# Thirty-eight filler matmuls between the items of a two-layer attention and MoE kernel

## The chip, the cores and the metric

The kernel runs on one Trainium2 chip, on all 8 of its NeuronCores. Each core works alone on two of the 16 sequences; there is no exchange between cores. The time is the device time of the slowest core, in microseconds (us). Engines are called PE (TensorE matmul), PEld (TensorE weight load), DVE (VectorE), ACT (ScalarE), POOL (GpSimd) and SP (SyncE), as in the profile.

## What is computed

The input is x of shape (16, 512, 128) in float32; d = 128, 16 heads of 8. Two layers are computed, each with an attention branch and a feed-forward branch over the same normalised input:

```python
x  = L0_attn_x
xn = layernorm(x)
x  = x + L0_attn(xn) + L0_ffn(xn)
xn = layernorm(x)
x  = x + L1_attn(xn) + L1_ffn(xn)
```

- L0_attn: layer norm with gamma and beta, q, k, v projections, causal softmax attention with a relative bias per head (clipped at distance 128), output projection, plus its input.
- L0_ffn: an RMS norm, attention with a key and value latent of width 64 and rotary positions, causal, then an RMS norm and a top-1 mixture of 4 experts of width 512.
- L1_attn: a log map of the tokens, full (not causal) softmax attention whose queries are scaled by a small two-layer network with tanh, output projection, a projection back.
- L1_ffn: a router over 32 experts of width 64 (top 4 of 8 groups, top 8 experts), gated SiLU experts and one shared expert.

So each sequence has three attentions (called a = 0, 1, 2 in the kernel) and two mixtures. The change touches none of this.

## The kernel before, in words

Each core holds two sequences ("batches" b = 0 and 1). The whole work is cut into items such as `("zT", b)` (transposes of the normalised tokens), `("qk0", b)` (a projection), `("mx", b, u, qt, heads)` (scores whose row maximum is taken by DVE), `("st", b, u, g, pair, s)` (scores again, transposed, for the exponential), `("pv", ...)` (probabilities times values), `("fin", ...)` (transposes of a finished quad of heads), `("mrow", b, u)` (transpose of the row maxima), `("moe0", b, n)`, `("down0", b, n)`, `("moe1", b, n)`, `("down1", b, n)` (the mixtures).

The order of all items is written out by hand in `TURNS` (line 94). Each letter takes the next item of one of four streams (c = chain, d = down projections, m = row maxima, s = scores, p = values), a small letter for batch 0, a capital for batch 1. `both_batches` turns it into `ORDER`, and every engine's program is a loop over `ORDER` that does its own part of each item: PE's loop is at line 636, ACT's at 860, DVE's and POOL's further down. Every engine works through its part strictly in this order. Between engines there are only semaphores.

PSUM has 8 banks. Three pairs of banks ("slots" 0 to 2) go round among the items of `PAIR_KINDS`; bank 7 is slot 3. It holds the accumulator `ACC` of a mixture while one is under way; outside these stretches the items of `SINGLE_KINDS` (latT, v1, mrow, fin, woT and others) use it. `bank_places` (line 151) walks through `ORDER` and gives each item its slot and the number of uses of that slot before it. PE's `claim` waits on the semaphore of the slot (`free0` to `free3`) until the readers of the item before have increased it to twice that number.

For a row maximum, PE writes up to 1024 columns of scores into a slot (matmul at line 570, with the bias or the causal mask added by small matmuls of 64 columns at line 584), and DVE reduces them (line 1124) and frees the slot. For a score tile, PE writes a slot (line 597), in attention 0 DVE adds the near bias in place (line 1141), ACT takes the exponential (line 939) and frees the slot, and PE multiplies with the values (line 623). When all row maxima of half an attention are there, DVE splits them (lines 1132, 1133), PE transposes them (line 694, item mrow), ACT copies the row (line 926), and a DMA puts it into the stacks.

At the start, PE runs ten matmuls of the identity with itself, and after the transposes of batch 0 three more (`WARMING = 10, 3`, line 194). They write the first 128 columns of bank 7 and nothing reads them:

```python
            def warm(n):
                for _ in range(n):
                    nc.tensor.matmul(ACC[:, 0:128], ident[:], ident[:], start=True, stop=True)

            warm(WARMING[0])
```

In float32 each such matmul stands as two MATMUL records (line 632) in the trace. The first moe0 item (line 743) is the 245th of 668 items; up to there the work consists of the first projections, the row maxima and the attentions 0 and most of 1.

Of the kernel before, what the change touches and what calls it, by code (L numbers as in the profile page):

```python
# [32 lines left out]
UNITS = [(0, 0), (1, 0), (1, 1), (0, 1), (2, 0), (2, 1)]  # L33
# [16 lines left out]
def keys_of(a, qt):  # L50
    return T if a == 2 else 128 * (qt + 1)
# [4 lines left out]
def max_items(u):  # L56

    a = UNITS[u][0]
    out = []
    for first in (0, 4):  # L60
        for qt in (3, 0, 2, 1):
            heads = T // keys_of(a, qt)
            if heads < 4:
                out += [("mx", u, qt, tuple(range(hl, hl + 2 * heads, 2))) for hl in range(first, first + 4, 2 * heads)]
            elif first == 0:
                out += [("mx", u, qt, (0, 2, 4, 6))]
    return out


def score_items(u):  # L70

    return [("st", u, g, pair, s) for g in range(2) for s in range(len(steps_of(UNITS[u][0]))) for pair in range(2)]


def value_items(u):
# [6 lines left out]
CHAIN = [(kind,) for kind in ("ln xn zT qk0 v0 latln q1 latn q1hi latT k1 k1hi v1".split())]  # L82
# [3 lines left out]
CHAIN += [("moe1", HT), ("glu", HT), ("topk",), ("v2",), ("combT",)]  # L86
CHAIN += [(kind, n) for n in range(HT) for kind in ("moe1", "glu", "comb")] + [("y1",), ("woT", 2), ("wo", 2)]
DOWN = [("down0", n) for n in range(HT // 2)] + [("down1", n) for n in (HT, *range(HT))]
STREAMS = dict(c=CHAIN, d=DOWN, m=sum((max_items(u) + [("mrow", u)] for u in range(len(UNITS))), []),
               s=sum((score_items(u) for u in range(len(UNITS))), []),  # L90
               p=sum((value_items(u) for u in range(len(UNITS))), []))


TURNS = (
    "ccccCcCccCcCCmcmmCcmCmmccmMCmcmMMCmMCMmMCmMCmMMMssMmsmsmmpmsspsMmmMpmspMMMpmMmCMsMMssMmMsMppSSSpSSPS"
    "PsmsPmsmsMmpsmsmSpSpSSPSPpsSPsmmPmspssmPMspSMpmSSpSMMmPSmSPmsMPsMsMspsmsmpSMSPpMmSpSPSSmPsmMPssPMsps"
    "mMsMpMMpSpSMcMSScmmMmPSSPMScMPScmSSPPSScssPPcsspPcssdMCcCpMMpssdcCpdCssdcCMppsscSSpdcSdSpcdCcdcccPPS"
    "ScDCCcDSSSPDCccCcccDCPcDSSPcDSPPCPCCDDCCcCmCcccmCCCdcCCcccccCcccccccddcccmmdCdCmmdcccccmcCcCcmddmmmc"
    "dcccccCccccccdCdmmcmdccccccMMdccCMdMMcdccmCddCMMcCMDDcCCCCCCmCDCMCMCCmCDmmmDCMCCCCmsDDsMDsMspMMCCCCC"
    "CCCmsCpDsMsDsmMpmsmpmsDpsmCspsmspmsCCCCCCCCsMpMDSMpMSSDmSPSCMSPpSMPSmSDSmPSmCCCCCCCCPSPMSMSCPmMSMSMP"  # L100
    "sMPMssDMspsMspsMspssPpMssppssspspSSpSSPSSPSpSPSSPcSPSPSScPSPSDPDPCCC"
)


def both_batches():

    rest = {(b, name): iter(steps) for b in range(BATCHES) for name, steps in STREAMS.items()}
    order = []
    for turn in TURNS:
        b = int(turn.isupper())  # L110
        step = next(rest[b, turn.lower()])
        order.append((step[0], b) + step[1:])
    assert len(order) == BATCHES * sum(len(steps) for steps in STREAMS.values())
    return order
# [6 lines left out]
PAIRS = 3  # L121
# [29 lines left out]
def bank_places():  # L151

    places, uses, recent, mixtures, before_mixture = {}, [0] * (PAIRS + 1), list(range(PAIRS)), 0, {}
    for item in ORDER:
        if item[0] == "down0" and item[2] == 0 or item[0] == "down1" and item[2] == HT:
            mixtures += 1
            before_mixture[item[1:2] + (item[0] == "down1",)] = uses[PAIRS]
        elif item[0] in ("y0", "y1"):
            mixtures -= 1
        if item in FULL:  # L160
            slot = PAIRS if item[0] in SINGLE_KINDS and not mixtures else recent[0]
            if slot < PAIRS:
                recent.remove(slot)
                recent.append(slot)
            places[item] = (slot, uses[slot])
            uses[slot] += 1
    return places, before_mixture


PLACES, BEFORE_MIXTURE = bank_places()  # L170


def quad_of(b, u, g):
# [18 lines left out]

SPARES = 4
WARMING = 10, 3

STORED = 16 * 2 * 3
LOADED = 16 * 4
# [72 lines left out]
def layers_kernel(nc, x, out, w0, w1, w1k, w2, m0_up, m0_down, m0_b2, m0_gate, m1_gate_w, m1_up_w, m1_down_w,  # L270
# [5 lines left out]
    with ctx:  # L276
# [47 lines left out]
        sem = {n: ctx.enter_context(nc.semaphore(n)) for n in SHARED_EVENTS}  # L324
# [85 lines left out]
        def _(sp):  # L410
# [45 lines left out]
            def load_weights(b, n):  # L456

                turn = WEIGHTED["comb", b, n]
                if turn >= PLACES_OF_WEIGHTS:

                    _, before, tile = list(WEIGHTED)[turn - PLACES_OF_WEIGHTS]
                    sp.wait_ge(ev[before]["weighted"], tile + 1)
                place = turn % PLACES_OF_WEIGHTS
                for half in range(2):
                    row = weights_out[b, 2 * n + half].unsqueeze(0).broadcast_to((64, T))
                    sp.dma_start(weights[64 * half:64 * half + 64, place], row).then_inc(sem[f"weights{place}"], 16)
# [57 lines left out]
        def _(pe):  # L524
# [4 lines left out]
            def claim(key):  # L529
                slot, uses = PLACES[key]  # L530
                if uses:
                    pe.wait_ge(sem[f"free{slot}"], 2 * uses)
                return place_of(key)[0]
# [96 lines left out]
# [6 lines that stand above are left out]
            for item in ORDER:  # L636
                kind, b = item[0], item[1]
                m, e = mem[b], ev[b]
                if kind == "zT":
                    r = claim(item)  # L640
                    transposes(PS[:, r, :], m.za, given=e["za"]).then_inc(e["zaT"], 1)
                    transposes(PS[:, r + 1, :], m.zb, given=e["zb"]).then_inc(sem["full"], 1)
                    if b == 0:
                        warm(WARMING[1])
                elif kind == "qk0":
# [33 lines left out]
                elif kind == "mx":  # L679
                    u = item[2]  # L680
# [8 lines left out]
                elif kind == "mrow":  # L689
                    u = item[2]  # L690
# [6 lines left out]
                elif kind == "st":  # L697
                    u = item[2]
# [36 lines left out]
                elif kind == "moe0":  # L735
                    n = item[2]
# [11 lines left out]
                elif kind == "down0":  # L748
                    n = item[2]
# [54 lines left out]
                elif kind == "moe1":  # L804
                    n = item[2]
# [4 lines left out]
                elif kind == "down1":  # L810
                    n = item[2]
# [11 lines left out]
        def _(act):  # L823
# [36 lines left out]
            for item in ORDER:  # L860
# [66 lines left out]
                elif kind == "st":  # L927
                    a = UNITS[item[2]][0]
                    n, w = TILES[item], step_width(a, item[5])
                    if n >= 4:  # L930
                        act.wait_ge(sem[f"probs_used{n % 4}"], n // 4)
                    elif n == 0:

                        for _, staged in STAGED_IN_PROBS:
                            act.wait_ge(ev[staged]["scr_w"], STORED)
# [372 lines left out]
        def _(pool):  # L1308
# [48 lines left out]
            for item in ORDER:  # L1357
# [77 lines left out]
                elif kind == "st" and UNITS[item[2]][0] == 1:  # L1435

                    tile = probs[:, TILES[item] % 4]
                    freed(pool, item)
                    for _, c in steps_of(1)[item[5]]:
                        last = pool.affine_select(tile[:, :, c:c + 128], tile[:, :, c:c + 128], [[0, 2], [1, 128]],  # L1440
                                                  ALU.is_ge, 0.0, base=0, channel_multiplier=-1)
                    last.then_inc(sem["masked"], 1)
                elif kind == "qk2":
                    freed(pool, item)
                    parts(e, k3, 1, 0, m.rk)
                    pool.wait_ge(e["hi"], 6)
                    step(pool.tensor_tensor(m.qf, m.qf, q3[:, 0, :], ALU.subtract))
                    parts(e, q3, 1, 2, m.qf)
                elif kind == "comb":

                    n = item[2]
                    hidden = m.hid1[silu_place(n) % HIDDEN]
                    freed(pool, ("moe1", b, n))
                    turn = WEIGHTED[item]
                    place = turn % PLACES_OF_WEIGHTS
                    pool.wait_ge(sem[f"weights{place}"], 32 * (turn // PLACES_OF_WEIGHTS + 1))
                    pool.tensor_tensor(hidden, hidden, weights[:, place], ALU.mult).then_inc(e["weighted"], 1)  # L1457
                elif kind == "wo" and item[2] == 2:

                    pool.wait_ge(e["ssq"], 2)  # L1460
                    step(add(S[9], S[6], 1.0))
                    sum_power(S[9], S[9], 1e-6, 0.5).then_inc(e["rstd"], 1)
# [77 lines left out]
```

## Time and profile before

| what | value |
|---|---|
| time of the kernel, median of 3 runs | 491.23 us (489.77 to 492.81) |
| the profiled execution, span of its slowest core | 486.7 us (core 4; core 0 has 486.6) |
| spans of the 8 cores in it | 480.4 to 486.7 us |
| PE busy, core 0 | 432.9 us, 89% of the span |
| DVE busy, core 0 | 331.4 us, 68% |
| ACT busy, core 0 | 264.1 us, 54% |
| POOL busy, core 0 | 137.7 us, 28% |

The span runs from the first to the last instruction of a core. The runs' times are device times and hold what lies around the span as well; the median is 4.5 us above the profiled execution's longest span, and no device time of the profiled execution itself is listed beside it. The page of the profile was made from core 0; the rows by stretch further below are of core 4 unless they name another core. Busy times of PE overlap for matmuls that run beside each other, so a full window of PE is not PE at its peak.

### The profile page before, as it was taken

Reading aid. Unit: us, or ns where it says so; the run is one execution under the profiler, and the core shown is the slowest. Engines: PE = TensorE matmul, PEld = TensorE weight load, DVE = VectorE, ACT = ScalarE, POOL = GpSimd, SP = SyncE. Lnnn points to the kernel's source line nnn. Section 1 sums busy time; section 2 is a strip of 40 time slices with the busy share of each in tenths; the row PEclk is TensorE's granted clock in tenths of the full one; section 3 lists DMA queues with packets and bytes.
Section 4 is the critical chain, followed back from the end, with each engine's and each line's share of the span. In section 5 each row is a group of like instructions: output and inputs, shape, how many; then the busy total and the mean of one; then the engine's idle time right before and its main releaser. Section 6 shows DMA issues by size and latency. Waiting matters only on the chain.

```text
span 486.6 us, 8482 instructions; the slowest of 8 cores (480.4 to 486.7 us)
## 1 busy us (share of the span) xinstructions
PE 432.9 (89%) x3082; PEld 185.9 (38%) x3082; DVE 331.4 (68%) x597; ACT 264.1 (54%) x386; POOL 137.7 (28%) x224
## 2 busy tenths in 40 slices
PE   6698868588989899999999979999999999989992
PEld 5355533333444543544444344334333323222121
DVE  3898598978787875663646367778778676676132
ACT  4653233267877775545254436412222787879972
POOL 4366550002243350200220423464343213030011
PEclk9976558879999999999999988999999999999998
DMA  7765529720503000000000451766152100000000
GB/s 197 265 195 165 163 84 289 265 68 3 121 15 67 4 1 1 2 3 0 0 1 0 134 127 57 200 205 150 34 170 84 64 4 1 2 1 2 2 22 22
DMA packets 30512, 38.81 MB, mean 80 GB/s; under 512 B 3516, under 2 KB 24896, under 8 KB 29568
## 3 DMA queue, kind: packets, MB, share of 16 engines
q1 hardware_dynamic: 29416, 37.76, 27.1%
q10 hardware_dynamic: 1056, 0.52, 0.4%
q8 instruction: 24, 0.39, 0.3%
q14 instruction: 16, 0.13, 0.1%
HBM read 27.98 MB, written 10.09 MB: 78 GB/s over the span
## 4 chain that ended last, share of the span: by engine, by line
PE 46%; issue 7%; ACT 6%; DVE 5%; POOL 3%; POOLq 0%; DVEq 0%; ACTq 0%
PE PS L623 7%; PE PS L743 5%; PE PS L819 5%; PE PS L808 4%; PE PS L756 4%; PE PS L597 4%; PE PS L809 4%; ACT probs L939 3%; PE PS L570 3%; PE PS L554 2%; DVE nmax L1124 2%; PE PS L710 1%; PE PS L549 1%; PE PS L777 1%; PE PS L745 1%
## 5 line engine op out<-in xcount | busy, mean ns | idle before, releaser
L1124 DVE TENSOR_REDUCE nmax<-PS 128x2 f32<-128x1024 f32 (+3 forms) x152 | 171.7, 1162 | 30.7 <-PE PS L584 16.6
L939 ACT ACTIVATE probs<-PS 128x1024 f32<-128x1024 f32 (+1 forms) x160 | 142.9, 940 | 56.0 <-DVE PS L1141 38.4
L570 PE MATMUL PS<-kst,qst 48*128 48x512 bf16 (+3 forms) x384 | 64.6, 356 | 14.6 <-ACT probs L939 7.6
L597 PE MATMUL PS<-qst,kst 50*128 50x512 bf16 (+3 forms) x384 | 55.9, 342 | 7.7 <-ACT probs L939 3.5
L623 PE MATMUL PS<-probs,vb 128*9 128x512 f32 (+3 forms) x512 | 55.2, 514 | 2.6 <-ACT probs L939 1.5
L1440 POOL TENSOR_SCALAR_AFFINE_SELECT probs<-probs 128x256 f32<-128x256 f32 x64 | 25.2, 407 | 83.3 <-ACT probs L939 82.7
L1141 DVE TENSOR_TENSOR PS<-PS,biasT 128x512 f32<-128x512 f32 x64 | 36.6, 623 | 11.7 <-PE PS L597 11.5
L1329 POOL TENSOR_TENSOR st<-st,const 128x4 f32<-128x4 f32 x34 | 23.6, 704 | 73.8 <-ACT zb L952 49.1
L570 PEld LDWEIGHTS PS<-kst,qst 48*128 48x128 bf16 x384 | 19.7, 98 | 54.8 <-issue 16.7
L597 PEld LDWEIGHTS PS<-qst,kst 50*128 50x128 bf16 x384 | 15.7, 95 | 57.5 <-ACT probs L939 19.9
L1457 POOL TENSOR_TENSOR t<-t,biasT 128x512 f32<-128x512 f32 x22 | 27.8, 1267 | 32.7 <-DVE t L1305 25.5
L1022 ACT ACTIVATE t<-PS 128x512 f32<-128x512 f32 x24 | 14.3, 597 | 41.7 <-PE PS L809 39.3
L808 PE MATMUL PS<-zaT,gw 128*128 128x512 f32 x64 | 33.8, 610 | 0.2
L809 PE MATMUL PS<-zaT,uw 128*128 128x512 f32 x64 | 32.7, 592 | 0.0
L743 PE MATMUL PS<-zaT,up 128*128 128x512 f32 x64 | 30.5, 599 | 0.0
L1457 POOL TENSOR_TENSOR rq<-rq,biasT 128x512 f32<-128x512 f32 x10 | 12.7, 1266 | 52.6 <-DVE rq L1305 52.6
L1305 DVE TENSOR_TENSOR t<-t,PS 128x512 f32<-128x512 f32 x24 | 16.4, 686 | 13.4 <-ACT t L1022 12.7
L623 PE MATMUL PS<-probs,va 128*9 128x512 f32 (+3 forms) x256 | 23.5, 472 | 2.0 <-ACT probs L939 1.5
L819 PE MATMUL PS<-t,dw 128*128 128x512 f32 x44 | 23.5, 623 | 0.0
L584 PE MATMUL PS<-identb,biasR 64*128 64x64 bf16 x448 | 19.8, 208 | 0.0
L584 PEld LDWEIGHTS PS<-identb,biasR 64*128 64x128 bf16 x448 | 17.2, 107 | 5.6 <-issue 2.9
L809 PEld LDWEIGHTS PS<-zaT,uw 128*128 128x128 f32 x64 | 12.2, 190 | 15.3 <-issue 15.3
(256 smaller groups left out, 597.6 us busy)
## 6 DMA issues: line engine op xcount, KB each, us to landing
biasT<-scratch_weights SPq DMA_DIRECT2D x64, 128.0 KB, 3.4
qst<-scratch_parts SPq DMA_DIRECT2D x24, 192.0 KB, 3.5
kst<-scratch_parts SPq DMA_DIRECT2D x24, 192.0 KB, 4.5
biasT<-in_rel_t SPq DMA_DIRECT2D x2, 1024.0 KB, 11.4
scratch_parts<-q SPq DMA_DIRECT2D x5, 384.0 KB, 4.2
scratch_parts<-k SPq DMA_DIRECT2D x5, 384.0 KB, 2.5
scratch_parts<-q SPq DMA_DIRECT2D x5, 256.0 KB, 3.2
scratch_parts<-k SPq DMA_DIRECT2D x5, 256.0 KB, 2.3
```

The lines of the kernel that those rows point to most:

```text
L570: mm = nc.tensor.matmul(PS[:, place + i, c - keys:c], stack_of(m.qst, i)[:, s, hl // 2, qt * 128:(qt + 1) * 128], stack_of(m.kst, i)[:, s, ...
L584: mm = nc.tensor.matmul(PS[:, place + i, k0:k0 + 64], table, identb[rows, 64 * i:64 * i + 64], start=False, stop=(half == 1 and kt == near ...
L597: mm = nc.tensor.matmul(PS[:, ring + i, c:c + T - q0], stack_of(m.kst, i, ROWS + MAX_PARTS)[:, u % 2, hl // 2, kt * 128:(kt + 1) * 128], s ...
L623: mm = nc.tensor.matmul(PVT[32 * j:32 * j + DH + 1, q0:T], v[:, kt, 8 * hf + 4 * g + j, :], probs[:, tile, j % 2, c:c + T - q0], start=(kt ...
L743: nc.tensor.matmul(PS[:, r + i, :], up0[:, 2 * n + i, :], m.z2T, start=True, stop=False)
L808: nc.tensor.matmul(PS[:, r, :], gw, m.hT, start=True, stop=True)
L809: nc.tensor.matmul(PS[:, r + 1, :], uw, m.hT, start=True, stop=True).then_inc(sem["full"], 1)
L819: nc.tensor.matmul(ACC, lhs, m.hid1[p % HIDDEN], start=(n == HT), stop=(n == HT - 1))\
L939: act.activation(probs[:, n % 4, :, 0:w], PS[:, r:r + 2, 0:w], ACT.Exp, scale=1.0 if a == 0 else RSQ8).then_inc(free, 2)
L1124: dve.tensor_reduce(m.nmax[:, s, qt].rearrange("p (n i) -> p i n", i=2) [:, :, heads[0] // 2:heads[-1] // 2 + 1], PS[:, place:place + 2, 0 ...
L1141: last = dve.tensor_tensor(PS[:, r:r + 2, c:c + w], PS[:, r:r + 2, c:c + w], biasT[:, h:h + 2, 0:w], ALU.add)
L1457: pool.tensor_tensor(hidden, hidden, weights[:, place], ALU.mult).then_inc(e["weighted"], 1)
```

## The change

40 items `("warm", n)`, 20 for each batch, are added as a fifth stream `f`, and `TURNS` gets 40 letters f or F; with these letters taken out, it is the string of before, and all other items keep their order and their slots. At such an item PE runs one matmul of the identity with itself into bank 7 (`warm(KEPT_WARM)`, with `KEPT_WARM = 1`), but only where no mixture's accumulator is in that bank. That holds for 38 of the 40; at the other two nothing is done. Before the matmul PE waits until the last item that used bank 7 has been read (`free3`). No other engine does anything at these items, and nothing reads their output.

Where the 38 stand on PE (items counted in the order of before): 2 before zT of batch 0; 1 before q1 of batch 0; 2 between zT and qk0 of batch 1; then 7 among the first row maxima (1 before item 22, the fifth mx of batch 0; 2 before item 30, v1 of batch 0; 2 before item 35; 1 each before items 36 and 37); 9 among the first score tiles, before items 47 to 58; 12 before items 80 to 87, that is between v1 of batch 1 and mrow of batch 0, unit 1; 4 single ones before items 96, 100, 120 and 126; and 1 after the last item of all.

```diff
+FILLERS = [("warm", n) for n in range(20)]
-STREAMS = dict(c=CHAIN, d=DOWN, m=sum((max_items(u) + [("mrow", u)] for u in range(len(UNITS))), []),
+STREAMS = dict(c=CHAIN, f=FILLERS, d=DOWN, m=sum((max_items(u) + [("mrow", u)] for u in range(len(UNITS))), []),
...
 TURNS = (
-    "ccccCcCccCcCCmcmmCcmCmmccmMCmcmMMCmMCMmMCmMCmMMMssMmsmsmmpmsspsMmmMpmspMMMpmMmCMsMMssMmMsMppSSSpSSPS"
...
+    "cFFcccCcCfccCfcFCCmcmmCcmCfmmccmMCmffcmMMCFfmFMfCMmMCmMCmMfFMMssFMfmFsmFFFsmmFpmsspsMmmMpmspMMMpmMmC"
+    "FMsMFFfMfFsfsfMFFFFmMsMppSSSfpSSPfSPsmsPmsmsMmpsmsmSpSfpSSPSPfpsSPsmmPmspssmPMspSMpmSSpSMMmPSmSPmsMP"
...
 def bank_places():
...
+    idle_bank = {}
     for item in ORDER:
...
         elif item[0] in ("y0", "y1"):
             mixtures -= 1
+        elif item[0] == "warm" and not mixtures:
+            idle_bank[item] = uses[PAIRS]
...
+PLACES, BEFORE_MIXTURE, IDLE_BANK = bank_places()
...
+KEPT_WARM = 1
...
             for item in ORDER:
                 kind, b = item[0], item[1]
                 m, e = mem[b], ev[b]
-                if kind == "zT":
+                if item in IDLE_BANK:
+
+                    if IDLE_BANK[item]:
+                        pe.wait_ge(sem["free3"], 2 * IDLE_BANK[item])
+                    warm(KEPT_WARM)
+                elif kind == "zT":
```

## Rows read from the trace of the kernel before

**Rows 1.** Spans and mean granted clock, by core.
```profile
core 0: 486.6 us, clock 0.934
core 1: 482.0 us, clock 0.945
...
core 4: 486.7 us, clock 0.934
```

**Rows 2.** Granted TensorE clock in 40 slices of the span, core 0.
```profile
PEclk9976558879999999999999988999999999999998
```

**Rows 3.** Core 4 by stretch: from:to, length, busy by engine, PEclk, DMA share, GB/s.
```profile
40.00:54.00 14.00, 11.75 (x159) 9.25 (x158) 11.55 (x12) 3.78 (x6) 11.26 (x13) 0.51 0.66 193
54.00:74.00 20.00, 13.92 (x160) 5.93 (x162) 18.03 (x24) 6.80 (x9) 7.28 (x6) 0.66 0.51 148
74.00:91.00 17.00, 10.55 (x160) 5.63 (x152) 16.64 (x23) 6.01 (x8) 0.00 (x0) 0.99 0.98 310
91.00:108.00 17.00, 13.93 (x136) 4.87 (x138) 13.16 (x23) 10.47 (x15) 0.48 (x2) 0.70 0.22 59
```

**Rows 4.** Waits of DVE on core 4, in 41:56, in 54:74 and in 91:109.
```profile
DVE nmax L1124 <- PE PS L584: 2.3, 3, 0.9
...
DVE nmax L1124 <- PE PS L584: 1.8, 2, 1.1
...
DVE nmax L1124 <- PE PS L584: 2.0, 3, 1.4
DVE PS L1141 <- PE PS L597: 1.6, 2, 1.1
```

**Rows 5.** From 31 to 178 us, core 0 and then core 1, as in Rows 3.
```profile
31.00:178.00 147.00, 121.45 (x1598) 60.14 (x1598) 123.07 (x173) 84.16 (x123) 51.90 (x88) 0.84 0.39 113
...
31.00:178.00 147.00, 120.15 (x1626) 59.77 (x1627) 125.39 (x178) 85.82 (x123) 52.83 (x93) 0.88 0.39 108
```

**Rows 6.** Lines 667 (cores 0, 1) and 743 (cores 0, 1, 4): durations, first and last start.
```profile
L667 PE MATMUL PS<-ident,za x16: 272/372/447, 33.1 to 53.1; 128*64 128x128 f32 x16
...
L667 PE MATMUL PS<-ident,za x16: 272/372/447, 31.6 to 50.6; 128*64 128x128 f32 x16
...
L743 PE MATMUL PS<-zaT,up x64: 592/592/697, 182.4 to 276.6; 128*128 128x512 f32 x64
...
L743 PE MATMUL PS<-zaT,up x64: 592/592/697, 177.4 to 271.7; 128*128 128x512 f32 x64
...
L743 PE MATMUL PS<-zaT,up x64: 592/592/697, 178.7 to 273.0; 128*128 128x512 f32 x64
```

**Rows 7.** PE's timeline on core 4, first 12 us: start, length, idle before.
```profile
3.81 4.64 PE L632 MATMUL PS<-ident 128*128 128x128 f32 x20 [3.81 <-DMA ident<-in_eye]
8.62 1.21 PE L549 MATMUL PS<-ident,za 128*128 128x128 f32 x4 [0.18 <-ACT za L842]
...
10.83 0.83 PE L632 MATMUL PS<-ident 128*128 128x128 f32 x6
```

**Rows 8.** Core 4 from 42 to 56 us, as in Rows 3.
```profile
42.00:56.00 14.00, 13.10 (x160) 9.64 (x162) 11.46 (x13) 4.13 (x7) 9.34 (x11) 0.58 0.63 196
```

**Rows 9.** Core 4 in stretches of 4 us, as in Rows 3.
```profile
56.00:60.00 4.00, 2.07 (x46) 1.13 (x42) 3.52 (x4) 1.32 (x3) 3.11 (x3) 1.00 0.04 11
...
80.00:84.00 4.00, 2.65 (x50) 1.28 (x50) 3.90 (x7) 1.02 (x1) 0.00 (x0) 1.00 1.05 340
...
88.00:92.00 4.00, 1.13 (x12) 0.46 (x12) 4.00 (x5) 1.02 (x1) 0.00 (x0) 0.91 0.72 238
92.00:96.00 4.00, 2.85 (x34) 1.71 (x38) 3.54 (x7) 2.10 (x3) 0.00 (x0) 0.50 0.04 16
```

**Rows 10.** Timelines of ACT and of DVE on core 4 after v1 of batch 1.
```profile
86.11 0.60 ACT L919 ACTIVATE vb<-PS 128x512 f32<-128x512 f32 x1 [4.17 <-PE PS L554]
...
87.75 1.22 DVE L1124 TENSOR_REDUCE nmax<-PS 128x4 f32<-128x1024 f32 x1
```

**Rows 11.** Core 4 from 140 to 250 us, as in Rows 3.
```profile
140.00:250.00 110.00, 106.55 (x926) 49.07 (x923) 68.90 (x134) 63.14 (x104) 26.30 (x62) 1.00 0.04 9
```

More of the change, by code:

```diff
@@ L94 @@
 TURNS = (
-    "ccccCcCccCcCCmcmmCcmCmmccmMCmcmMMCmMCMmMCmMCmMMMssMmsmsmmpmsspsMmmMpmspMMMpmMmCMsMMssMmMsMppSSSpSSPS"
[L96 to L101, printed above, removed]
+    "cFFcccCcCfccCfcFCCmcmmCcmCfmmccmMCmffcmMMCFfmFMfCMmMCmMCmMfFMMssFMfmFsmFFFsmmFpmsspsMmmMpmspMMMpmMmC"
+    "FMsMFFfMfFsfsfMFFFFmMsMppSSSfpSSPfSPsmsPmsmsMmpsmsmSpSfpSSPSPfpsSPsmmPmspssmPMspSMpmSSpSMMmPSmSPmsMP"
+    "sMsMspsmsmpSMSPpMmSpSPSSmPsmMPssPMspsmMsMpMMpSpSMcMSScmmMmPSSPMScMPScmSSPPSScssPPcsspPcssdMCcCpMMpss"
+    "dcCpdCssfdcCMppsscSSpdcSdSpcdCcdcccPPSScDCCcDSSSPDCccCcccDCPcDSSPcDSPPCPCCDDCCcCmCcccmCCCdcCCcccccCc"
+    "ccccccddcccmmdCdCmmdcccccmcCcCcmddmmmcdcccccCccccccdCdmmcmdccccccMMdccCMdMMcdccmCddCMMcCMDDcCCCCCCmC"
+    "DCMCMCCmCDmmmDCMCCCCmsDDsMDsMspMMCCCCCCCCmsCpDsMsDsmMpmsmpmsDpsmCspsmspmsCCCCCCCCsMpMDSMpMSSDmSPSCMS"
+    "PpSMPSmSDSmPSmCCCCCCCCPSPMSMSCPmMSMSMPsMPMssDMspsfMspsMspssPpMssppssspspSSpSSPSSPSpSPSSPcSPSPSScPSPS"
+    "DPDPCCCf"
 )
@@ L166, in bank_places @@
             uses[slot] += 1
-    return places, before_mixture
-PLACES, BEFORE_MIXTURE = bank_places()
+    return places, before_mixture, idle_bank
+PLACES, BEFORE_MIXTURE, IDLE_BANK = bank_places()
 def quad_of(b, u, g):
```

## The prediction

> **What bounds the kernel now.** I read the spans and clocks of the cores first. The slowest cores, 0 and 4, have a mean granted clock of 0.934, core 1 one of 0.945 and a span 4.6 us shorter [rows 1]. So the clock is worth microseconds here. The 40 slices of core 0 show where it is low: full in the long middle, and between 0.5 and 0.8 in slices 3 to 8, the first quarter [rows 2]. The windows of core 4 say the same by stage: 0.51 in 40:54, 0.66 in 54:74, 0.99 in 74:91, 0.70 in 91:108 [rows 3]; from 140 to 250 us it is 1.00 [rows 11]. Where the lower of the two levels (1.2 of 2.4 GHz) was granted, the mean falls towards 0.5, so the time at half clock is twice the missing share: 2 x 0.49 x 14 = 13.7 us, 2 x 0.34 x 20 = 13.6 us and 2 x 0.30 x 17 = 10.2 us, 37.5 us in these three.
>
> But in the same rows PE isn't what is busiest. DVE works 11.55 of 14, 18.03 of 20, 16.64 of 17 and 13.16 of 17 us [rows 3], on row maxima and bias additions that have no clock to win. The waits of DVE say how much of its time PE really takes: 2.3 us in 41:56, 1.8 us in 54:74 and 2.0 + 1.6 = 3.6 us in 91:109 [rows 4], together 7.7 us. Only behind that, from about 110 us on, is PE the bound (106.55 of 110 us busy [rows 11]), at full clock. So PE at half clock costs at most what DVE waits for it, and what is won there is handed on to the PE-bound rest, which starts earlier by as much.
>
> **What a microsecond at half clock costs.** The cores run the same program and differ in their luck with the clock, which is an experiment made already. From 31 to 178 us core 0 has a clock of 0.84, core 1 of 0.88 [rows 5]: 2 x 0.16 x 147 = 47.0 us against 35.3 us at half clock. From the first latent transpose (line 667) to the first expert matmul (line 743) core 0 takes 182.4 - 33.1 = 149.3 us and core 1 177.4 - 31.6 = 145.8 us [rows 6]. That is 3.5 us for 11.7 us, 0.30 us for each microsecond at half clock. For the 37.5 us of core 4 it would come to 11 us, more than the 7.7 us that DVE waits; so the last of it must be cheaper than 0.30, and 7.7 us is the roof for a clock that never falls.
>
> **The change part by part.** It removes nothing and adds 38 fillers on PE. The price of one is read from the thirteen that are there: ten take 4.64 us, 0.46 us each, and three take 0.83 us, at most 0.28 us each [rows 7]; the first ten run at the lower level, the three at full clock (the clock record starts after the ten). All together: 38 x 0.28 = 10.6 us, or 38 x 0.46 = 17.5 us of PE time. Nearly all of it must lie in PE's waits, or the change is lost.
>
> - The first five, up to 27 us. Two stand before zT of batch 0. The ten warming matmuls end 0.18 us before PE's next work, which waits for ACT [rows 7]; two more at 0.46 us are 0.92 us, of which the pipelined tail and the wait hide some 0.6 us. I charge 0.3 us, bounds 0 and 0.75 (0.92 - 0.18). The one before q1 and the two before qk0 of batch 1 stand where DVE is busy with older work; I charge 0, and 0.9 us if that cover were gone.
> - Seven between 35 and 52 us. Six of them run at half clock, 6 x 0.46 = 2.8 us, in a stretch in which PE is busy 13.10 of 14 us [rows 8] and DVE already waits 2.3 us [rows 4]. This is the one place where fillers push real work back. Against it: they stand for dense activity where the clock now stays down although PE is nearly full (0.58 [rows 8]); if they bring full clock back even 4 us sooner, PE gains about half of these 4 us, 2 us. I take a net of 0. Bounds: 2.8 us lost, or the whole 2.3 us of DVE's waits won.
> - Nine between 57 and 72 us. PE is busy 2.07 of 4 us in 56:60 [rows 9], and the clock falls after that. Two or three fillers of 0.28 us lift 2.07 to about 2.8; the stretch 80:84 with 2.65 kept full clock [rows 9]. It is a close call. DVE is the bound (18.03 of 20 [rows 3]), so at most 1.8 us can be won [rows 4]; I take 0.8, bounds 1.8 won and 0.8 lost.
> - Twelve between 85 and 94 us. PE is busy 1.13 of 4 us in 88:92, and the next 4 us run at 0.50 [rows 9]. Five to seven of the fillers fall into these 4 us, 1.4 to 2.0 us more, which gives 2.5 to 3.1 and should hold the clock. They are hidden themselves, as DVE is full there (16.64 of 17 us [rows 3]; 4.00 of 4 [rows 9]). One has a wait of its own: it follows v1 of batch 1, and bank 7 is free only when ACT has copied it, at 86.11 + 0.60 = 86.71 us. Behind it PE's whole queue stands, first the row maximum that DVE starts at 87.75 us [rows 10]. 86.71 + 0.28 + some 0.6 us for that item's matmuls is 87.6 us: just in time. I charge 0, and 1.2 us if v1 or ACT comes later. With the clock up, the 3.6 us of DVE's waits in 91:109 [rows 4] shrink; some stay, as in the full-clock stretches around. I take 2.2 us, bounds 0.5 and 3.6.
> - Four single ones from 98 to 118 us, on a PE that is nearly the bound: 4 x 0.28 = 1.1 us at the most, 0 at the least; I charge 0.3. Where one waits for bank 7, the reader was done long before, or the item after it needs the same bank. The last filler, after everything, runs beside the final output work: 0.
>
> Sum: -0.3 + 0 + 0.8 + 2.2 - 0.3 = 2.4 us won by a typical core. The slowest core counts. Core 0 is late by the first part (expert matmuls at 182.4 us), core 4 by the rest: from 178.7 us it takes 308.0 us, core 0 only 304.2 [rows 1, 6]. Core 0's long low stretch from 40 to 77 us [rows 2] is what fillers prevent best; core 4's later loss isn't touched. With one of the two reasons for a late core thinned out, the slowest of eight should win a little more than the typical one; I add 0.6 us. That is 3.0 us: 486.7 - 3.0 = 483.7 us of span. The median of the runs lies 4.5 us above that span, with the same distance 491.2 - 3.0 = 488.2 us.
>
> The rule of the Trainium skill that speaks against any such change is in its page "TensorE: Matmul & The Clock Gate", Part 1: a current limit takes a whole die to 13/16 of its clock once three of its cores run dense matmuls. By that rule PE-bound stretches on eight cores would never be granted full clock, and more filler work would only feed the limit. The trace doesn't agree: PE is busy 106.55 of 110 us and the clock is 1.00 [rows 11], and the fillers add less than that density.
>
> **The rivals.**
> 1. *The clock is kept nearly everywhere and DVE's waits go.* Then up to 7.7 us of waits less the 0.6 us charged: about 6 us, 485.2 us. For it: the clock's falls follow the thin stretches exactly [rows 9]. Against it: at full clock DVE still waits for PE, and the fall near 40 us comes after a wait of PE for a chain through other engines in which no filler stands.
> 2. *Hidden anyway.* The half-clock time goes, but DVE was the bound and the fillers' own cost takes the rest: between 1 us won and 1 us lost, about 491.0 us. For it: DVE's 18.03 of 20 us [rows 3]. Against: the comparison of cores 0 and 1.
> 3. *Fillers in front of the row maxima, slower.* Six fillers at half clock between 43 and 52 us hold back row maxima for which DVE waits already. Their price is 2.8 us, less nothing if the clock doesn't come back sooner, and the fillers at both ends of the quarter add 0.6 us: 3.4 us lost, less 1 us won around 100 us, so 493.6 us. It decides from the point where DVE's wait in 41:56 grows beyond about 4 us. For it: 13.10 of 14 us busy [rows 8]. Against it: the clock is at half there although PE is dense, so a little more density is likely to lift it.
> 4. *The fillers don't raise the clock or lower it*, because more work on all cores lowers what is granted. Each 0.01 of clock lost over 140:250 would cost 1.1 us [rows 11]; a loss of 0.05 gives 5.5 us, 496.7 us. Only the density that already runs at 1.00 speaks, and against it.
>
> **How the numbers follow.** Chances: forecast (1 to 4.9 us won) 0.50, rival 1 0.22, rival 2 0.16, rival 3 0.10, rival 4 0.02. A measurement of this kernel can tell about 1% from no change, 4.9 us. Faster by over 1% (below 486.3 us) is rival 1 for the most part and a little of the forecast's edge: 0.24. Slower by over 1% (above 496.1 us) is rival 4 and the tail of rival 3: 0.03. Within 1%: 0.73. The forecast's own range is 486.3 to 490.2 us. The range for 8 in 10 reaches into rival 1 below and to the middle of rival 3 above: 484.3 to 492.6 us.
>
> **What would show it.** Right: 76 more matmul records of line 632's kind; on most cores a clock above 0.9 in 91:108 and the first expert matmul near 176 us; DVE's waits for PE in 91:109 below 2 us; the spans of the cores closer together; PE's waits in 85:94 filled with fillers and DVE full there as before. The stretch around 40:48 still at half clock. Wrong: a clock in 54:108 as low as before; DVE's waits on line 584 in 41:56 above 4 us; DVE idle near 87 us behind the filler that waits for ACT's copy; or a first expert matmul before 173 us, which would say that DVE's waits weren't the roof.

## The result, and the profile after

The changed kernel takes 494.02 us (median of 13 runs), the kernel before 489.84 us in the same series; the ratio is 1.0072, 95% interval 1.0052 to 1.0091. It is slower by 0.7%, 3.5 us, where 3.0 us of gain were forecast, and outside the stated range. Every ratio here is of the means without the executions in which one die was slowed, so it is not the quotient of the medians.

The spans of the cores and their clocks, changed kernel [rows 1]:

```profile
core 3: 493.5 us, clock 0.935
core 4: 488.5 us, clock 0.948
core 5: 483.9 us, clock 0.955
```

The fillers did what they are for: the mean clock of the eight cores rises from 0.941 to 0.948. And yet seven of the eight spans are longer than all but two of the spans before: their mean goes from 483.6 to 488.1 us. Core 4 by stretch [rows 3]:

```profile
40.00:54.00 14.00, 11.99 (x117) 8.96 (x116) 10.18 (x11) 3.12 (x5) 11.70 (x13) 0.56 0.71 199
54.00:74.00 20.00, 17.03 (x211) 10.62 (x209) 17.38 (x22) 6.91 (x10) 7.38 (x7) 0.80 0.32 95
74.00:91.00 17.00, 12.24 (x172) 6.58 (x170) 16.04 (x21) 5.70 (x8) 0.00 (x0) 0.95 0.99 272
91.00:108.00 17.00, 15.60 (x122) 9.39 (x122) 13.27 (x21) 6.72 (x9) 0.00 (x0) 0.65 0.53 166
```

The clock is clearly better only in 54:74 (0.80 for 0.66). In 91:108, where the forecast had most of its gain, it is worse (0.65 for 0.70), and PE is now busy 15.60 of 17 us. DVE does less work in 40:54 than before (10.18 for 11.55 us): it is held back. Its waits in 41:58, and then in 91:109 [rows 4]:

```profile
DVE nmax L1135 <- PE PS L590: 5.3, 4, 2.1
...
DVE nmax L1135 <- PE PS L590: 3.3, 3, 2.1
DVE PS L1152 <- PE PS L603: 0.6, 2, 0.4
```

The wait in the first stretch is 5.3 us in 41:56 too, for 2.3 us before (3.0 us if one reads on to 58), beyond the 4 us that the prediction named as the sign of its rival 3; in the second 3.6 us become 3.9 us. The k1 matmuls of the two batches (first start, last start) and the expert matmuls [rows 6] on core 4:

```profile
L684 PE MATMUL PS<-rk,W1k x4: 589/626/665, 38.7 to 57.5; 64*128 64x512 f32 x4
...
L754 PE MATMUL PS<-zaT,up x64: 592/592/697, 184.2 to 278.5; 128*128 128x512 f32 x64
```

Before, the same row of k1 was

```profile
L673 PE MATMUL PS<-rk,W1k x4: 589/626/742, 38.2 to 54.2; 64*128 64x512 f32 x4
```

so from the first k1 to the last 18.8 us pass instead of 16.0 us, 2.8 us lost between 38 and 58 us. The first expert matmul comes at 184.2 us instead of 178.7 us, 5.5 us later, and what follows is not longer (488.5 - 184.2 = 304.3 us for 308.0 us). All eight cores say the same: on the mean v1 of batch 1 ends at 89.3 us for 86.8 us, the first expert matmul comes 94.3 us after that for 92.3 us, and the rest takes 304.5 us for 304.5 us. The whole loss is made before the first expert matmul, and in two places.

**The first place, the seven fillers.** PE's timeline on core 4 (start, length, idle before):

```profile
50.70 0.50 PE L576 MATMUL PS<-kst,qst 48*128 48x384 bf16 x2
50.99 0.42 PE L590 MATMUL PS<-identb,biasR 64*128 64x64 bf16 x8
51.34 0.80 PE L638 MATMUL PS<-ident 128*128 128x128 f32 x2
52.07 0.50 PE L576 MATMUL PS<-kst,qst 48*128 48x384 bf16 x2
```

The filler (two records) starts at 51.34 and the next item at 52.07 us: 0.73 us, where 0.46 us had been read from ten fillers in a row. A filler right behind another adds less: the two pairs among the seven take 1.15 us each, so 0.42 us for the second. PE has no gap here, and DVE waits for the row maximum behind it.

**The second place, the filler behind v1 of batch 1.** PE, ACT and DVE on core 4 [rows 10]:

```profile
87.56 1.13 PE L560 MATMUL PS<-W1k,rk 64*128 64x128 f32 x8
89.44 0.80 PE L638 MATMUL PS<-ident 128*128 128x128 f32 x2 [0.75 <-ACT vb L930]
90.17 0.39 PE L576 MATMUL PS<-kst,qst 48*128 48x256 bf16 x2
...
91.88 1.65 PE L638 MATMUL PS<-ident 128*128 128x128 f32 x6
```
```profile
88.79 0.60 ACT L930 ACTIVATE vb<-PS 128x512 f32<-128x512 f32 x1 [4.17 <-PE PS L560]
```
```profile
91.10 1.23 DVE L1135 TENSOR_REDUCE nmax<-PS 128x4 f32<-128x1024 f32 x1 [0.59 <-PE PS L590]
```

PE finishes v1, stands still for 0.75 us until ACT has copied bank 7, and runs the filler in 0.73 us. The row maximum behind it starts at 90.17 us, and DVE, which before had never to wait there, waits 0.59 us. In the same moment the clock falls; the stretches of 4 us from 88 us on are

```profile
88.00:92.00 4.00, 3.25 (x32) 2.17 (x30) 3.28 (x6) 0.60 (x1) 0.00 (x0) 0.67 1.02 349
92.00:96.00 4.00, 4.00 (x21) 2.78 (x22) 3.60 (x6) 1.02 (x1) 0.00 (x0) 0.50 0.97 358
96.00:100.00 4.00, 4.00 (x20) 2.97 (x20) 2.60 (x4) 1.51 (x2) 0.00 (x0) 0.50 0.17 64
100.00:104.00 4.00, 3.77 (x45) 1.78 (x48) 2.62 (x3) 1.18 (x2) 0.00 (x0) 0.62 0.02 6
```

and in them eleven fillers stand, each at the price of the lower level: from 92 to 100 us PE is busy all the time, and DVE, which was to be the roof here, only 2.60 us of the second 4.

The hole by itself is not what costs. The same filler has the same 0.75 us in front of it on all eight cores. On core 7 the clock stays up behind it:

```profile
89.99 0.49 PE L638 MATMUL PS<-ident 128*128 128x128 f32 x2 [0.75 <-ACT vb L930]
...
89.00:105.00 16.00, 12.14 (x143) 7.20 (x141) 15.17 (x26) 7.59 (x10) 0.00 (x0) 1.00 0.69 208
```

and there the first expert matmul comes 91.7 us after v1, sooner than the 92.3 us before. On cores 5 and 6, where the clock is low for 3.4 us only, it is 92.1 us; on cores 0 to 4, where it is low for 10 to 14 us, 95.5 to 96.3 us. So what costs in this place is the clock at half over eleven fillers, about 4 us on a core that it hits.

### The profile page after: what moved, and what is told of

Read it like the earlier page. It is cut to its first block, busy times and chain, and to the rows that moved or that the text cites. A ratio compares the mean times of both kernels' runs of the same rounds, so it can differ in the third digit from the quotient of the medians.

```text
span 493.5 us, 8634 instructions; the slowest of 8 cores (483.9 to 493.5 us)
## 1 busy us (share of the span) xinstructions
PE 445.3 (90%) x3158; PEld 198.0 (40%) x3158; DVE 332.0 (67%) x597; ACT 264.6 (54%) x386; POOL 137.6 (28%) x224
## 4 chain that ended last, share of the span: by engine, by line
PE 42%; issue 6%; ACT 6%; DVE 5%; POOL 4%; DMA 3%; SPq 0%; POOLq 0%; DVEq 0%; ACTq 0%
PE PS L629 7%; PE PS L830 5%; PE PS L767 4%; PE PS L754 4%; PE PS L603 4%; PE PS L819 4%; PE PS L820 3%; ACT probs L950 3%; PE PS L576 3%; DVE nmax L1135 2%; PE PS L560 2%; DMA kst<-scratch_parts 1%; PE PS L721 1%; PE PS L555 1%; PE PS L788 1%
## 5 line engine op out<-in xcount | busy, mean ns | idle before, releaser
L576 PE MATMUL PS<-kst,qst 48*128 48x512 bf16 (+3 forms) x384 | 63.6, 353 | 13.7 <-DMA kst<-scratch_parts 5.5
L576 PEld LDWEIGHTS PS<-kst,qst 48*128 48x128 bf16 x384 | 19.5, 97 | 53.2 <-issue 22.7
L603 PEld LDWEIGHTS PS<-qst,kst 50*128 50x128 bf16 x384 | 15.6, 95 | 54.0 <-issue 18.4
L638 PE MATMUL PS<-ident 128*128 128x128 f32 x102 | 26.8, 407 | 5.1 <-DMA ident<-in_eye 3.0
L638 PEld LDWEIGHTS PS<-ident 128*128 128x128 f32 x102 | 20.7, 283 | 10.3 <-DMA ident<-in_eye 3.0
L590 PE MATMUL PS<-identb,biasR 64*128 64x64 bf16 x448 | 18.7, 202 | 0.0
```

Of the source, the lines that this page charges most:

```text
L576: mm = nc.tensor.matmul(PS[:, place + i, c - keys:c], stack_of(m.qst, i)[:, s, hl // 2, qt * 128:(qt + 1) * 128], stack_of(m.kst, i)[:, s, ...
L603: mm = nc.tensor.matmul(PS[:, ring + i, c:c + T - q0], stack_of(m.kst, i, ROWS + MAX_PARTS)[:, u % 2, hl // 2, kt * 128:(kt + 1) * 128], s ...
```

## The experiments

All ratios are to the kernel before, run beside it on the same chip; the interval is 95%.

| run | what | ratio | interval |
|---|---|---|---|
| changed | 38 fillers | 1.0072 | 1.0052 to 1.0091 |
| e1 | without the seven | 1.0045 | 1.0020 to 1.0070 |
| e2 | without the twelve | 1.0048 | 1.0027 to 1.0068 |
| e3 | without the one behind v1 | 1.0026 | 1.0003 to 1.0049 |
| e4 | 38 waits, no filler | 1.0011 | 0.9990 to 1.0032 |
| e5 | without the seven and the one | 1.0003 | 0.9983 to 1.0024 |
| e6 | fillers in bf16 | 1.0011 | 0.9992 to 1.0031 |
| e7 | bf16, without the seven, the one, the late ones | 0.9989 | 0.9965 to 1.0014 |
| e8 | only the one behind v1 | 1.0021 | 1.0003 to 1.0040 |
| e9 | bf16, only the first five and the nine | 0.9997 | 0.9975 to 1.0019 |
| e10 | two fillers at each place | 1.0013 | 0.9989 to 1.0037 |
| e11 | the one behind v1 moved one item later | 0.9990 | 0.9964 to 1.0016 |
| e12 | only the seven | 1.0042 | 1.0016 to 1.0068 |
| e13 | as e7, but the one moved and two of the late ones kept | 0.9974 | 0.9954 to 0.9994 |
| e14 | before, row maxima over half the columns | 0.9835 | 0.9821 to 0.9850 |
| e15 | changed, the same | 0.9903 | 0.9879 to 0.9927 |
| e16 | e7, the same | 0.9813 | 0.9792 to 0.9835 |

Three theories were put against each other. Theory A: a filler in a dense stretch at half clock is paid in full. Theory B: the filler that waits for bank 7 is what costs. Theory C: more filler work lowers the clock later on.

**e1, e2, e3: leaving some out.** One list and one condition are added to the changed kernel:

```diff
+DROPPED = [(0, 2), (0, 3), (0, 4), (1, 3), (0, 5), (1, 4), (0, 6)]      # e1
+DROPPED = [(1, 12), (1, 13), (1, 14), (0, 9), (0, 10), (1, 15), ...]    # e2
+DROPPED = [(1, 12)]                                                     # e3
-        elif item[0] == "warm" and not mixtures:
+        elif item[0] == "warm" and not mixtures and item[1:] not in DROPPED:
```

> The seven fillers between items 22 and 37 are left out, the other 31 stay. The trace after the change has batch 0's second k transpose-to-latent stretch (first k1 matmul to the second latent transposes) 3.4 us longer than before on core 4. Theory A (fillers are paid in full where the TensorE is dense at half clock): about 3 us of that come back, so the time is about 491.3 us, between the kernel before and the changed one. Theory B (the loss comes from the filler behind v1 of batch 1 alone, which waits for bank 7): no change against the changed kernel, 494 us. Theory C (more filler work lowers the clock later on): 491 to 494 us, with a higher clock from 90 us on.

> The twelve fillers between items 80 and 87 are left out, the other 26 stay. Theory A: the stretch from the first fin to the third mrow goes back from 18.6 us to about 14 us; in the end 2 to 3 us come back, so about 491.5 us. Theory B: the same, as the filler that waits is among the twelve. Theory C: the same time with a lower clock in 90:104 than in the changed kernel.

> Only the one filler right behind v1 of batch 1, which waits for the scalar engine's copy of bank 7, is left out; 37 stay. Theory A: about 0.5 us comes back at most (its own 0.8 us), 493.5 us, and the clock still falls near 89 us on most cores. Theory B: the TensorE has no hole of its own near 88 us, the clock stays up through 90:104 on most cores, the other eleven cost half as much, and about 3 us come back, 491 us.

Without the seven, 0.27% (1.3 us) of the loss is back, less than theory A's 3 us at the end. The two intervals overlap, so the size is loose. In its own place nothing is left of the cost: v1 ends at 87.1 us on the mean of the cores, and the k1 row of core 4 is 38.2 to 53.8 us, 15.6 us.

```profile
L685 PE MATMUL PS<-rk,W1k x4: 589/626/664, 38.2 to 53.8; 64*128 64x512 f32 x4
```

Without the one behind v1, 0.46% (2.2 us) is back; without all twelve it is 0.24%, a difference inside the intervals. That one of the twelve brings back as much as all of them speaks for theory B, and core 4 shows why. The same stretches as above, one filler fewer:

```profile
88.00:92.00 4.00, 2.94 (x39) 2.12 (x39) 3.88 (x7) 0.60 (x1) 0.00 (x0) 1.00 1.00 336
92.00:96.00 4.00, 3.02 (x30) 2.09 (x27) 4.00 (x7) 1.10 (x2) 0.00 (x0) 1.00 0.90 326
96.00:100.00 4.00, 3.07 (x51) 1.81 (x53) 3.75 (x5) 2.62 (x4) 0.00 (x0) 1.00 0.04 17
100.00:104.00 4.00, 2.83 (x32) 1.32 (x35) 3.55 (x10) 2.86 (x4) 0.00 (x0) 1.00 0.75 165
```

The clock stays at 1.00 throughout, DVE is nearly full until 100 us, and the eleven fillers lie in PE's gaps. And yet PE has a hole just as long here, behind the row maxima that follow v1:

```profile
90.11 0.39 PE L577 MATMUL PS<-kst,qst 48*128 48x512 bf16 x2 [0.74 <-DVE nmax L1136]
```

So it is not the length of one hole that decides. Counted over the cores: with the filler in front of the row maximum (changed kernel and e1) the clock falls within 2 us of v1's end on 14 of 16 cores; without it (e3 and e5) it falls so on 2 of 16, and is at half around v1 already on 2 more. The filler makes the fall far more frequent; why it does is not shown. Where the clock holds in e3, on six cores, the first expert matmul comes 91.6 us after v1, 0.7 us sooner than before and not the forecast's 2.2 us.

**e4: the waits without the matmuls.** `warm(KEPT_WARM)` is left out.

> The 38 places keep their wait for bank 7, the 38 matmuls are left out. Theory A (the matmuls' own time is what costs): the time of before within 0.5 us, 490 us. Theory B (the waits cost, chiefly the one behind v1): 1 to 1.5 us above before where the row maximum behind it comes late, and the clock falls near 89 us: 491.5 us.

1.0011 with 1 inside the interval: 0.5 us or nothing. The waits alone don't carry the loss. The clock falls behind v1 here as well, for 7 to 14 us, but with no filler to run there the first expert matmul comes 92.3 us after v1, as before.

**e5 and e8, e12: do the two costs add up?**

```diff
+DROPPED = [(0, 2), (0, 3), (0, 4), (1, 3), (0, 5), (1, 4), (0, 6), (1, 12)]   # e5
```

In e8 all but (1, 12) are dropped, in e12 all but the seven of e1.

> The seven fillers between items 22 and 37 and the one right behind v1 of batch 1 are left out together; 30 stay. By itself, leaving out the seven brought 0.27% back and leaving out the one brought 0.46% back, of the 0.72% that the change cost. If the two costs are separate (theory A and B both hold), the ratio to the kernel before is about 0.999, 488 us, and the first expert matmul comes about 0.7 us sooner after the first latent transpose than before. If one hid the other (a roof elsewhere, such as the vector engine), the ratio stays at 1.002 to 1.003.

> Only the filler right behind v1 of batch 1 with its wait stays, 37 are left out. If its wait costs by itself (the row maximum behind it late for the vector engine): about 0.6 to 1 us, ratio 1.001 to 1.003. If its loss arises only together with the eleven fillers that run at half clock behind it: ratio 1.000 to 1.001, since without them the clock falls a little later anyway.

> Only the seven float32 fillers between items 22 and 37 stay. If their price is their own and independent of the others, the stretch from the first k1 matmul of batch 0 to the first of batch 1 is 3 us longer than before (18.4 against 15.5 us), and at the end 1.3 to 3 us are lost: ratio 1.003 to 1.006. If a later roof takes it up: 1.000 to 1.001.

Alone, the one behind v1 costs 0.21% (1.0 us) and the seven 0.42% (2.1 us), together 0.63% of the 0.72%; with both left out the ratio is 1.0003. Each of these numbers is loose by 0.2%, and within that the two costs add up to the loss. In e8 the middle of the expected 1.001 to 1.003 is met without the eleven behind it, so this filler with its wait costs something by itself (93.7 us from v1 to the first expert matmul, for 92.3 us). That the rest of its 2.2 us comes from the eleven behind it fits the cores of the changed kernel, but is too small to be told from the runs' times. In e12 the k1 row reads 19.5 us between first and last start (38.4 to 57.9), 3.5 us more than before, of which 2.1 us arrive at the end.

```profile
L685 PE MATMUL PS<-rk,W1k x4: 589/662/664, 38.4 to 57.9; 64*128 64x512 f32 x4
```

**e6: the same stream with one weight load.**

```diff
-                    warm(KEPT_WARM)
+                    if item[1:] in [(1, 0), (1, 1), (0, 0), (0, 1), (1, 2)]:
+                        warm(KEPT_WARM)
+                    else:
+                        nc.tensor.matmul(ACC, identb[:], identb[:].unsqueeze(1).broadcast_to((128, 4, 128)),
+                                         start=True, stop=True)
```

> All 38 places and waits stay. The 33 fillers behind the first five are one bf16 matmul of 512 columns instead of a float32 one of 128 columns, which the hardware runs as two passes with a weight load each. The stream is as long, but there is one weight load of about 0.10 us instead of two of 0.19 to 0.39 us. If a filler costs its stream only, no change: ratio 1.007. If the float32 weight loads are what makes a single filler cost 0.73 us at half clock, each costs about 0.5 us here, the dense stretches give back 1 to 1.5 us, and the ratio is 1.003 to 1.005.

1.0011: 0.6% (3.0 us) come back, more than expected. On core 4 the filler that took 0.73 us takes 51.28 - 50.74 = 0.54 us:

```profile
50.74 0.61 PE L652 MATMUL PS<-identb 128*128 128x512 bf16 x1
51.28 0.50 PE L576 MATMUL PS<-kst,qst 48*128 48x384 bf16 x2
```

The two pairs go from 1.15 to 0.97 us each and the last of the seven, now at full clock, from 0.72 to 0.32 us, which makes 1.0 us in all. On the mean of the cores v1 ends at 87.2 us for the changed kernel's 89.3 us, and the first expert matmul comes 92.6 us after it for 94.3 us: only core 3 is at half clock for long there, for five cores. How much of this is the shorter fillers and how much the clock was not taken apart. The run also changes the output from 128 to 512 columns of bank 7, so that one weight load is not its only difference.

**e11: the filler one item later.** Two letters of `TURNS` change places, `FM` becomes `MF`.

> All 38 fillers stay; only the one behind v1 of batch 1 changes places with the row maximum behind it, so that this row maximum is on its way before the TensorE waits for bank 7. If the wait in front of that row maximum was the cost: ratio as without this filler, 1.003. If the hole in the TensorE's work was the cost (the wait is still 0.3 to 0.6 us long, and the clock falls): 1.005 to 1.007.

0.9990, better than expected, with all 38 fillers in place. On core 4 the row maximum is issued beside the end of v1 and the hole shrinks to 0.40 us:

```profile
87.79 0.27 PE L576 MATMUL PS<-kst,qst 48*128 48x256 bf16 x1
87.90 0.22 PE L590 MATMUL PS<-identb,causal 64*128 64x64 bf16 x2
88.52 0.49 PE L638 MATMUL PS<-ident 128*128 128x128 f32 x2 [0.40 <-ACT vb L930]
```

On core 4 the clock holds, and the filler takes 0.42 us to the next item. It holds on cores 0, 4 and 5; on 2, 3 and 6 it is at half for 10.2 us. The mean from v1 to the first expert matmul is 92.6 us, as without this filler (92.7 us in e3), and the intervals of e3 and e11 overlap: moving the filler is as good as dropping it, and that it is better is not shown. So the place of the filler decides, ahead of the row maximum or behind it, more than its wait.

**e10: two fillers at each place.** `KEPT_WARM = 2`.

> Each of the 38 places runs two fillers. The second of a pair stands behind one of its own kind and was read as 0.42 us (half clock) or 0.22 us (full) from start to start, less than the 0.73 us of a single one at half clock. If fillers cost their time in the dense stretches and their clock gives nothing back: 24 of them at about 0.3 us more, some 4 to 6 us above the changed kernel, ratio about 1.017. If more density lifts the clock earlier and pays for itself: ratio 1.007 or less.

The price per filler gave 1.017. It is 1.0013: twice the fillers cost less than once. On core 4 the stretch 40:54 now has full clock where the changed kernel has 0.56:

```profile
40.00:54.00 14.00, 11.42 (x188) 8.69 (x185) 12.55 (x13) 3.67 (x6) 11.70 (x14) 1.00 0.57 158
```

and the k1 distance is 54.5 - 39.1 = 15.4 us, shorter than before. Five of the eight cores have 1.00 in this stretch and the other three 0.63, where the changed kernel has 0.51 to 0.61 on all; v1 ends at 86.8 us, as before. So the seven cost because the clock stayed down around them. That it was the fourteen which lifted it is likely but not shown alone: the fillers ahead of them were doubled too, and one core each of e3 and e11 has 1.00 there with the seven. The mean clocks of the cores are the highest of all runs:

```profile
core 0: 492.0 us, clock 0.952
...
core 4: 483.0 us, clock 0.976
```

But even at a mean over the cores of 0.964, against 0.941 before, the time is not below before's. The traces say where it goes: from v1 to the first expert matmul it takes 95.3 us on the mean, 3.0 us more than before, and 93.5 to 93.8 us on the four cores whose clock is full from v1 on. Even at full clock twenty-four fillers take more there than PE had to spare.

**e9, e7, e13: what is worth keeping.** e9 drops all but the first five and the nine, e7 drops the seven, the one and the last five, e13 drops the seven and the last three and moves the one; the fillers behind the first five are bf16 as in e6.

> Only the first five fillers and the nine between items 47 and 58 stay, the nine as bf16 matmuls of 512 columns. If the nine are what the kernel gains from (they cut the low clock of 60:74, and the third mrow section is shortened without a price), the ratio is 0.997 to 0.999. If nothing is to be won because the vector engine is the roof in that stretch, 1.000.

> The version that the runs so far point to: the seven, the one behind v1 and the last five single fillers are left out, and 20 of the 25 that stay are bf16 with 512 columns. Theories A and B: ratio 0.996 to 0.999, 486.5 to 488 us. If the vector engine is the roof of the whole quarter: 1.000.

> The version that the runs point to: bf16 fillers behind the first five, the seven left out, the one behind v1 of batch 1 moved behind the next row maximum, the last three fillers left out. If the costs found are all there are and the clock gives something back: ratio 0.995 to 0.998. If the vector engine is the roof of the quarter: 0.999 to 1.000, as without the moved filler (0.9989).

Only e13 is faster than the kernel before beyond its interval: 0.9974, 0.26% or 1.3 us. It is one of many comparisons and its interval reaches to 0.9994; in its profiled execution the first expert matmul comes at 179.2 us on the mean, the same as before. A gain is thus not shown. The first five and the nine give nothing measurable (0.9997).

**e14, e15, e16: is DVE the roof that keeps a better clock from paying?** The row maxima are taken over the first half of the columns; the second half is left out.

```diff
-                                      .rearrange("p i (n k) -> p i n k", n=len(heads)),
+                                      .rearrange("p i (n k) -> p i n k", n=len(heads))[:, :, :, 0:keys // 2],
```

> The kernel before, but the vector engine takes each row maximum over the first half of the columns only (the second half is left out), which cuts its largest group, 172 us, to about 95 us. If the vector engine is the roof of the first quarter, the first expert matmul comes many us sooner than 179 us and the time falls to 475 to 483 us. If the TensorE is the roof there, the time hardly moves: 486 to 490 us.

> The changed kernel (38 fillers) with the same halved row maxima. If the vector engine was the roof that kept the higher clock from paying, the loss against its counterpart with the fillers left out (the run before this one) shrinks or turns into a gain: -1 to +0.3%. If the fillers' price is independent of that roof, it stays 0.5 to 0.9% slower than the counterpart.

> The bf16 version without the seven, the one and the late ones, with the same halved row maxima. If the vector engine was the roof, this one is clearly faster than the kernel before with halved maxima: 0.5 to 1.5%. If not, the two are within 0.2%, as with whole maxima (0.9989).

Halving the row maxima wins 1.65% (8.1 us), so DVE does bound much of the time before the expert matmuls; the first of them comes on core 4 at 172.2 us instead of 178.7 us:

```profile
L743 PE MATMUL PS<-zaT,up x64: 592/592/697, 172.2 to 266.2; 128*128 128x512 f32 x64
```

But the fillers don't turn useful with it. The changed kernel is 0.9903 / 0.9835 = 1.0069 of its counterpart, as with whole maxima (1.0072), and e7 is 0.9813 / 0.9835 = 0.9978 where it was 0.9989, a difference inside the intervals. The traces are sharper. In e15 the clock is 1.00 in 84:104 on all eight cores, in e14 it is 0.83 on all; core 4 of the two, e15 first:

```profile
84.00:104.00 20.00, 16.55 (x203) 9.60 (x202) 14.74 (x31) 9.48 (x13) 0.00 (x0) 1.00 0.73 228
84.00:104.00 20.00, 13.79 (x175) 5.84 (x172) 13.81 (x27) 12.58 (x17) 0.83 (x2) 0.83 0.51 158
```

And still the first expert matmul comes 90.0 us after v1 in e15 and 89.1 us in e14. There the fillers cost more than a full clock gives back, even where DVE has little to do. Before v1 it is different: there e16 is 2.3 us ahead of e14 (81.9 for 84.1 us), while e7 was level with the kernel before (86.9 for 86.8 us). So DVE's row maxima seem to have kept the first fourteen fillers from paying. These are readings of one execution each.

## Why the prediction was wrong, point by point

- *DVE bounds the first quarter, PE the rest at full clock; a loss or gain in the quarter is handed on.* Right in kind. e14 shows the first, the expert matmuls (4.4 us later on the mean of the cores, the rest not longer) the second.
- *The price of a filler, 0.46 us at half clock.* Wrong where it mattered. That row is of ten in a row, whose records start every 0.21 us. Single between other items one takes 0.73 us, and its second record starts only 0.37 us after its first. With the times on the trace, two pairs at 1.15, 0.73 and 0.72 us, the six at half clock are 3.75 us of PE time instead of 2.8. That the two weight loads make the difference fits e6, but is argued.
- *Seven between 35 and 52 us, a net of 0.* The step that failed first. I let the returning clock pay for them; it stayed at 0.51 to 0.61 on all eight cores, and on core 4 DVE's wait grew by 2.3 to 3.0 us. Alone they cost 2.1 us at the end (e12). Rival 3 named this place, mechanism and mark; its 0.10 was too little. Its 2.4 us of loss come nearest to the 3.5 measured, in part by luck, as it had no word on the second place.
- *The filler that waits for ACT's copy, charged 0, bound 1.2 us.* The step that failed most: 2.2 us with the others in place (e3). "Just in time" was true where the clock stayed up: on core 7 of the changed kernel no cost of the wait can be read. It didn't ask whether the clock stays up behind this filler, with eleven more to run: it fell within 2 us of v1 on seven of the eight cores.
- *Twelve between 85 and 94 us, 2.2 us won.* Without the one behind v1 the clock stays at 1.00 from 88 to 104 us on six of eight cores, as forecast for all. The gain there is 0.7 us on these cores, not 2.2, and the other two lose 3.5 us. The term was mis-sized even where its mechanism came true: DVE's waits of 3.6 us were taken as what the clock costs. On core 3 before, the first expert matmul came 91.6 us after v1 with 6.8 us at half clock in between, as on e3's cores with none. In the ratios, adding the eleven to a clean version changes little (e9 0.9997 to e7 0.9989).
- *Nine between 57 and 72 us, 0.8 us won.* The clock is better (0.80 for 0.66); with the first five the measured gain is 0.1 us, and anything from 1.2 us won to 0.9 us lost fits e9's interval. Whether the term was mis-sized can't be told; e16 suggests that DVE's row maxima take the gain.
- *The first five and the four single ones, 0.3 us charged for each group.* No run takes them alone, so these terms stay open.
- *0.30 us for each microsecond at half clock.* Wrong as a price for other microseconds. It came from a single pair of cores, and from core 0's low stretch of 37 us. In e10 the core mean goes from 0.941 to 0.964, 2 x 0.023 x 487 = 22 us less at half clock, and the price would give 6.7 us; the result is between 0.5 us won and 1.8 us lost, with 76 fillers to pay. Some of it is the fillers' own time (e10, 1.1 to 1.5 us behind v1 where the clock is full) and some DVE's row maxima (e16 before v1); the shares stay open.
- *0.6 us more for the slowest core, the spans closer together.* Wrong way round. In the profiled executions the slowest core lies 3.1 us above the mean of the eight before and 5.4 us after: the clock falls behind v1 on some cores only.
- *The rule of the Trainium skill, "TensorE: Matmul & The Clock Gate", Part 1, that dense work on many cores lowers the clock.* The mean granted clock is the highest with the most PE work, in e10, so theory C falls. And in 140:250 before, every core has PE busy for 105.8 to 106.6 of 110 us with a clock of 0.98 to 1.00, which the rule would not allow. But its level of 13/16 does appear, in e10 too; core 2 there:

```profile
303.00:317.00 14.00, 14.00 (x36) 5.21 (x34) 9.01 (x13) 3.30 (x6) 7.70 (x10) 0.81 0.75 210
```

Each of e9 to e16 has such stretches of 3 to 15 us near 300 us, on two to four cores of a die, and some a second one 31 us later; the profiles of the kernel before, the changed kernel and e1 to e8, the latter on other chips, have none. e14 has it without any filler, so the fillers are not its cause. The prediction was right that the rule does not bound the stretches where the fillers stand, and had too little to dismiss the rule for the whole kernel.

## What to carry to other kernels

A filler on an in-order engine is priced where it stands: between other items and at the clock of that place, not from a row of its own kind. It is free only in a gap that the trace shows. Do not put one with a wait in front of an item that a busy engine needs next; move it behind that item. A filler that is free at full clock is paid for when the clock falls around it, so look at every core and not at one: the same filler cost nothing on core 7 and 4 us on cores 0 to 4. A better clock was worth less here than the waits of the engine at the bound suggested, so measure the price of the fillers against it before adding them.

## What the runs showed of the hardware

- A float32 matmul of 128 columns with its two weight loads took 0.73 us from its start to that of the next item as a single filler at half clock, and 0.32 to 0.42 us at full clock (changed kernel, core 4); behind its own kind it took 0.42 and 0.22 us. A bf16 matmul of 512 columns in its place took 0.54 us at half clock (e6, core 4).
- One filler at each place gave a ratio of 1.0072, two gave 1.0013. The clock in 40:54 was 0.51 to 0.61 on all cores of the changed kernel, and 1.00 on five of eight with two (e10).
- A hole of 0.75 us in PE's work did not decide the clock by itself. It stood behind v1 on all eight cores of the changed kernel; the clock then was low for 10 to 14 us on five, for 3.4 us on two and not at all on one. In e15 it stood there on all eight, and the clock stayed at 1.00 on all eight.
- On some chips whole groups of cores were granted 0.81 for 3 to 15 us near 300 us (e9 to e16); before and after were profiled without it.
